# A graph layer on one core: eleven half groups' source rows are made from one-hots and products instead of being gathered

**Trace summary.** How to read it: one execution, slowest core, us unless ns; L and a number is a source line. 1 busy time by engine, 2 the same in 40 slices (tenths; PEclk the granted TensorE clock), 3 DMA queues, 4 the chain that set the end, 5 groups by cost and what they waited for, 6 DMA issues and landing times. The chain is left out here.

```text
span 2452.7 us, 20099 instructions
## 1 busy us (share of the span) xinstructions
PE 985.3 (40%) x5708; PEld 434.4 (18%) x5708; DVE 1015.2 (41%) x1546; ACT 551.1 (22%) x530; POOL 1738.8 (71%) x1675
## 2 busy tenths in 40 slices
PE   5343333333333333333333333333333300577776
PEld 4111000101000000011000011010010100566662
DVE  3233322222222222223222223222223299799897
ACT  1000000000000000000000000000000098899975
POOL 7777777777777777777777777777777710688763
PEclk8655555555555555555555555555555555899998
DMA  8666455554555555554455544577754499888832
GB/s 232 158 153 163 122 125 129 122 122 122 122 122 131 129 124 121 124 122 122 124 125 125 125 121 122 153 204 202 205 122 122 105 339 389 277 295 290 275 107 105
DMA packets 247388, 398.27 MB, mean 162 GB/s; under 512 B 66782, under 2 KB 132124, under 8 KB 234736
## 3 DMA queue, kind: packets, MB, share of 16 engines
q1 hardware_dynamic: 141417, 284.10, 38.5%
q0 software_dynamic: 50048, 51.30, 11.3%
q10 hardware_dynamic: 55819, 61.63, 9.3%
HBM read 292.33 MB, written 104.56 MB: 162 GB/s over the span
## 5 line engine op out<-in xcount | busy, mean ns | idle before, releaser
L401 POOL DMA_INDIRECT rows<-p_table,src_idx x1496 | 1411.5, 943 | 456.0 <-issue 456.0
L450 PE MATMUL xg_ps<-ident,rows 128*128 128x128 f32 x564 | 246.3, 465 | 951.6 <-DMA rows<-p_table,src_idx 945.5
L577 ACT ACTIVATE z_sb<-z_ps 128x512 f32<-128x512 f32 x196 | 116.7, 596 | 1756.0 <-PE z_ps L474 1700.8
L727 DVE TENSOR_TENSOR z_sb<-z_sb,xg_ps 128x512 f32<-128x512 f32 x141 | 96.9, 687 | 984.7 <-PE xg_ps L450 956.3
L474 PE MATMUL z_ps<-into_z,with_w 128*64 128x512 f32 (+1 forms) x784 | 380.2, 1072 | 4.8 <-DMA into_z<-e_main 4.8
L450 PEld LDWEIGHTS xg_ps<-ident,rows 128*128 128x128 f32 x564 | 97.7, 186 | 1284.7 <-DMA rows<-p_table,src_idx 1041.1
L1044 POOL TENSOR_TENSOR h_buf<-h_buf,s_all 128x1536 f32<-128x1536 f32 x66 | 223.3, 3428 | 59.5 <-ACT h_buf L1015 59.5
L699 DVE TENSOR_TENSOR into_z<-d_in,node_ps 84x1024 f32<-84x1024 f32 x196 | 235.1, 1200 | 36.2 <-DMA d_in<-dst_f 36.2
L450 PE MATMUL q_ps<-ident,rows 128*128 128x128 f32 x186 | 75.7, 458 | 231.2 <-DMA rows<-p_table,src_idx 227.6
L729 DVE BATCH_NORM_STATS2 stats<-z_sb 128x512 f32 (+1 forms) x196 | 135.7, 692 | 56.8 <-DVEq L724 29.7
L1055 PE MATMUL sum_ps<-near,h_rows 128*64 128x76 f32 x3128 | 119.4, 233 | 63.5 <-DVE agg L1109 59.8
(11 more groups left out here) (150 smaller groups left out, 730.2 us busy)
## 6 DMA issues: line engine op xcount, KB each, us to landing
s_all<-edge_mem SPq DMA_DIRECT2D x102, 768.0 KB, 6.9
d_in<-dst_f SPq DMA_DIRECT2D x97, 672.0 KB
edge_mem<-z_sb ACTq DMA_DIRECT2D x97, 512.0 KB, 5.0
into_z<-e_main SPq DMA_DIRECT2D x98, 336.0 KB
near<-near_mem SPq DMA_DIRECT2D x65, 456.0 KB, 4.3
near_mem<-near_one SPq DMA_DIRECT2D x97, 304.0 KB, 3.2
rows<-p_table,src_idx POOLq DMA_INDIRECT x1496, 3.9
agg<-edge_mem SPq DMA_DIRECT2D x8, 768.0 KB, 7.7
```

Of the source, the lines that this page charges most:

```text
L401: gp.indirect_dma_start(out=to[0:size.tile, t, h, :], out_offset=None, in_=table, in_offset=bass.IndirectOffsetOnAxis(ap=which, axis=0)).t ...
L450: mm = pe.transpose(xg_ps[s][:, t * size.tile:(t + 1) * size.tile], rows[s][0:size.tile, t, :, :].rearrange("p h f -> p (h f)"), ident[0:s ...
L577: act.activation(z_sb[s][:, 0:size.half], z_ps[s % 2][:, 0:size.half], ACT.Copy).then_inc(e_copied, 1)
L727: v.tensor_tensor(z, z, xg_ps[s][:, part], ALU.add).then_inc(z_copied, 1)
```

**Timings so far.**

| | us |
|---|---|
| median of 3 runs | 2455.11 |
| lowest and highest run | 2453.25, 2455.11 |
| profiled execution, its own time | 2454.61 |
| span of the profiled execution | 2452.7 |
| busy in the span: POOL | 1738.8 |
| DVE | 1015.2 |
| PE | 985.3 |
| ACT | 551.1 |

**Reference program.**

```python
total_edge  = concatenate([x[src], x[dst], edge_attr], axis=-1)      # 200000 x 169
nbr_filter  = sigmoid(bn(total_edge @ W1.T + b1, g1, bt1))            # 200000 x 64
nbr_core    = softplus(bn(nbr_filter, g2, bt2))
agg         = segment_sum(nbr_filter * nbr_core, dst, 12500)
new_node    = x + bn(agg, g3, bt3)
out         = layernorm(x + new_node)
```

**Change tried.** For 11 half groups, POOL issues no gathers. Their source rows (64 features of 512 edges) are made in SBUF and PSUM over 14 groups each, from group 24 to 177. SP fetches the half group's 512 `src` numbers, the same to all partitions. DVE casts them to floats (`copy_src`) and copies them to a PSUM bank (`row_ps`). Then, for each of the 98 node numbers that a partition holds, DVE compares the 512 numbers with it (`make_hot_of`, one `tensor_scalar` of 128x512 into one of four buffers), and PE multiplies the 128 nodes' table rows with this one-hot (`product`), even nodes into output lanes 0 to 63 and odd ones into lanes 64 to 127 of one bank, all 49 of each summed there. Each of the 154 groups carries seven such pairs. ACT copies the sum to SBUF (`copy_unit`), and the group that needs it (39, 53, ... 179) adds it within `z_of`, with one more matmul; this group has four gathers instead of eight, and DVE adds the gathered half only.

With it, `turn` uses two PSUM banks in place of four from group 20 on, the twenty early fetches become seven from pair 80 on and thirteen from pair 91 on, DVE's groups are written out one by one, and POOL (after group 15) and ACT (after group 23) branch on `flag` too.

```diff
+RUN = 7
+UNIT_GROUPS = NODES_OF_P // RUN
+UNITS = 11
+MADE_FROM = 24
+MADE_TO = MADE_FROM + UNITS * UNIT_GROUPS
+USED_IN = [MADE_FROM + (u + 1) * UNIT_GROUPS + 1 for u in range(UNITS)]
+MADE_IN = dict(zip(USED_IN, range(UNITS)))
+TWO_BANKS_FROM = 20
+SHARED_GATHERS = 16
...
+            spare = [agg[:, n * HALF:(n + 1) * HALF] for n in range(12)]
+            src_int, src_row = spare[0].bitcast(I32), spare[1:3]
+            v_hots, made_sb = spare[3:7], spare[10:12]
+            row_ps = xg_ps[3]
+            made_ps = [q_ps[1][:].rearrange("p b w -> p (b w)"), xg_ps[2][:]]
+            FETCHES = [*range(EARLY, EARLY + 7), *range(EARLY), *range(EARLY + 7, EARLY + C_SLOTS)]
+            FETCHES_BEFORE, LATE_AT = 7, 91
...
+                def src_of(u):
+                    if u > 0:
+                        sp.wait_ge(row_copied, ROWS_COPIED + 2 * (u - 1) + 1)
+                    at = (USED_IN[u] * 2 + u % 2) * HALF
+                    sp.dma_start(src_int, src_rows[:, at:at + HALF].partition_broadcast(P)).then_inc(row_in, 16)
+
                 def load(j, s, bases, general):
...
+                    if isinstance(j, int) and LATE_AT <= j and FETCHES_BEFORE + 2 * (j - LATE_AT) < EARLY + C_SLOTS:
+                        if j == LATE_AT:
+                            sp.wait_ge(e_copied, USED_IN[-1] + 1)
+                        for n in range(2):
+                            if FETCHES_BEFORE + 2 * (j - LATE_AT) + n < EARLY + C_SLOTS:
+                                fetch_ahead(FETCHES_BEFORE + 2 * (j - LATE_AT) + n)
...
             def _(gp):
-                def gather(g, size, table):
+                def gather(g, size, table, halves=(0, 1)):
...
-                        for h in range(2):
+                        for h in halves:
...
+                gp.iota(nodes[:], [[1, NODES_OF_P]], base=0, channel_multiplier=NODES_OF_P, allow_small_or_imprecise_dtypes=True).then_inc(made, 1)
                 gp.wait_ge(p_stored, 16 * BLOCKS)
-                for g in range(X_GROUPS, GROUPS):
+                for g in range(X_GROUPS, SHARED_GATHERS):
                     gather(g, FULL, p_table)
...
+                def all_groups(general):
+                    for g in range(SHARED_GATHERS, GROUPS):
+                        if g in MADE_IN and not general:
+                            gather(g, FULL, p_table, (1 - MADE_IN[g] % 2,))
+                        else:
+                            gather(g, FULL, p_table)
...
+                gp.wait_ge(flag_set, 1)
+                spread = gp.value_load(flag[:], min_val=0, max_val=1)
+                with gp.If(spread > 0):
+                    all_groups(True)
+                with gp.Else():
+                    all_groups(False)
...
-                def turn(g, s, turns, size):
+                def turn(g, s, turns, size, general):
...
+                    elif general or g < TWO_BANKS_FROM:
+                        pe.wait_ge(z_copied, g - S + 1)
                     else:
-                        pe.wait_ge(z_copied, g - S + 1)
+                        pe.wait_ge(z_copied, g - 1)
...
                     mm.then_inc(turned, 1)
+                    if not general and isinstance(g, int) and MADE_FROM <= g < MADE_TO:
+                        for n in range(RUN):
+                            product((g - MADE_FROM) * RUN + n)
+
+                def product(n):
+                    u, node = divmod(n, NODES_OF_P)
+                    block, pair_of = divmod(node // 2, PAIRS)
+                    odd = node % 2
+                    hots = v_hots[n % len(v_hots)]
+                    pe.wait_ge(v_hot, V_HOTS + n + 1)
+                    if node == 0 and u >= 2:
+                        pe.wait_ge(unit_copied, UNITS_COPIED + u - 1)
+                    pe.matmul(made_ps[u % 2][odd * F:(odd + 1) * F, :], both_out[block][:, pair_of, 1, odd * F:(odd + 1) * F], hots,
+                              start=(node < 2), stop=(node >= NODES_OF_P - 2)).then_inc(multiplied, 1)
...
-                pe.wait_ge(made, 3)
+                pe.wait_ge(made, 4)
...
+                        if g in MADE_IN:
+                            u, made_half = MADE_IN[g], MADE_IN[g] % 2
+                            pe.matmul(to[(1 - made_half) * F:(2 - made_half) * F, :], with_w[s][:, 1 - made_half, :],
+                                      into_z[s][:, 1 - made_half, :], start=True, stop=True)
+                            lanes = to[made_half * F:(made_half + 1) * F, :]
+                            pe.matmul(lanes, with_w[s][:, made_half, :], into_z[s][:, made_half, :], start=True, stop=False)
+                            pe.wait_ge(unit_copied, UNITS_COPIED + u + 1)
+                            pe.matmul(lanes, fold[:, 0:F], made_sb[u % 2], start=False, stop=True).then_inc(e_ready, 1)
...
+                def copy_unit(u):
+                    act.wait_ge(multiplied, MULTIPLIED + (u + 1) * NODES_OF_P)
+                    act.activation(made_sb[u % 2], made_ps[u % 2], ACT.Copy).then_inc(unit_copied, 1)
...
+                def make_hot_of(n):
+                    u, node = divmod(n, NODES_OF_P)
+                    if node == 0:
+                        v.wait_ge(row_copied, ROWS_COPIED + 2 * u + 1)
+                        if n > 0:
+                            v.wait_ge(v_hot, V_HOTS + n)
+                        v.tensor_copy(row_ps, src_row[u % 2]).then_inc(row_copied, 1)
+                        v.wait_ge(row_copied, ROWS_COPIED + 2 * u + 2)
+                    if n >= len(v_hots):
+                        v.wait_ge(multiplied, MULTIPLIED + n - len(v_hots) + 1)
+                    v.tensor_scalar(v_hots[n % len(v_hots)], row_ps, nodes[:, node:node + 1], None, ALU.is_equal).then_inc(v_hot, 1)
+
+                def copy_src(u):
+                    v.wait_ge(row_in, ROWS_IN + 16 * (u + 1))
+                    if u >= 1:
+                        v.wait_ge(row_copied, ROWS_COPIED + 2 * u)
+                    v.tensor_copy(src_row[u % 2], src_int).then_inc(row_copied, 1)
...
+                    for n in hots[:4]:
+                        make_hot_of(n)
                     v.wait_ge(e_copied, g + 1)
...
+                    for n in hots[4:]:
+                        make_hot_of(n)
...
-                    with v.Fori(2, GROUPS // S - 1) as i:
-                        for s in range(S):
-                            group(i * S + s, s, i, FULL, general)
+                    if general:
+                        with v.Fori(2, GROUPS // S - 1) as i:
+                            for s in range(S):
+                                group(i * S + s, s, i, FULL, True)
+                    else:
+                        for g in range(2 * S, COUNTED):
+                            group(g, g % S, g // S, FULL, False)
```

More of the change, by code:

```diff
@@ L46 @@
 REACH = Q_ROWS
+NODES_OF_P = N_PAD // P
+RUN = 7
[7 more added lines that the diff above has]
+SHARED_GATHERS = 16
 class Halves:
@@ L599, in four @@
                         copy_z(g, s, i, FULL)
+                        if not general and g + 1 in MADE_IN:
+                            copy_unit(MADE_IN[g + 1])
                         load_q(s, i + 1, bases)
@@ L608, in _ @@
                     load_q(s, 0, bases)
-                for i in range(R_TURN):
+                for i in range(MADE_FROM // S):
                     four(i)
+                act.wait_ge(made, 4)
+                act.wait_ge(flag_set, 1)
+                spread = act.value_load(flag[:], min_val=0, max_val=1)
+                with act.If(spread > 0):
+                    for i in range(MADE_FROM // S, R_TURN):
+                        four(i, True)
+                with act.Else():
+                    for i in range(MADE_FROM // S, R_TURN):
+                        four(i)
                 for g in range(R_TURN * S, GROUPS):
@@ L678, in _ @@
                 v.wait_ge(iota_set, 1)
+                v.wait_ge(made, 4)
                 def near_of(j, s, turn):
@@ L711, in make_hot @@
                         v.sem_inc(hot_ready, 1)
+                def make_hot_of(n):
[14 more added lines that the diff above has]
+                    v.tensor_copy(src_row[u % 2], src_int).then_inc(row_copied, 1)
                 def group(g, s, turn, size, general):
                     lead = 1 if general else 2
+                    making = not general and size is FULL and isinstance(g, int) and MADE_FROM <= g < MADE_TO
+                    hots = range((g - MADE_FROM) * RUN, (g - MADE_FROM + 1) * RUN) if making else ()
                     if isinstance(g, int) and g + lead == GROUPS:
@@ L726, in group @@
                         v.wait_ge(turned, g + 1)
-                        v.tensor_tensor(z, z, xg_ps[s][:, part], ALU.add).then_inc(z_copied, 1)
+                        turned_rows = xg_bank(g, s, general)
+                        if not general and g in MADE_IN:
+                            gathered = slice((1 - MADE_IN[g] % 2) * F, (2 - MADE_IN[g] % 2) * F)
```

(7 more changed lines are left out.)

51 lines of the change are left out of this document (36 added, 15 removed).

**Outcome.** New time over old: 0.9783, so faster.

The changed kernel takes 2401.69 us (median of 4 executions, 2398.02 to 2403.66), the kernel before beside it on the same chip 2454.88 (2453.25 to 2455.11): a ratio of 0.9783, 95% interval 0.9766 to 0.98. The medians are 53.2 us apart. The profiled execution of the changed kernel took 2400.09 us, 54.5 less than that of the kernel before. The forecast was 48.5 less, 2406.5.

The account below looks back on a forecast made before the run. POOL's gathers were taken to bound stage 1: -54.9 + 0.2 (iota) + 4.0 (branch) + 2.2 (casts) = -48.5 us, giving 2406.5 us by the median; own range 2400 to 2416, 8-in-10 range 2398 to 2430.

Parts of the forecast that it names:

- What bounds: Stage 1: POOL's gathers, 1.248 us from start to start, set the time, with "issue" as their only releaser.
- the -54.9 of the forecast: POOL's path in stage 1: four gathers fewer in each of 11 groups, 44 x 1.248 = 54.9 us less.
- POOL's additions: On POOL's path: an iota of 98 columns, 0.2 us, and a flag load with a branch, 4.0 us.
- The branch: POOL between groups 15 and 16: flag load and branch cost 4.0 us, taken from DVE's idle time at stage 3.
- The lower bound: POOL's flag load and branch could cost 0 us if its queue hides them behind the gather in execution.
- Casts: DVE's 11 SBUF-to-SBUF casts of `copy_src` slow POOL's gathers by 0.2 us each, 2.2 together, bounds 0 and 5.6.
- the rule that the prediction sets it beside: DVE and GpSimd share SBUF ports; copies, casts and `tensor_scalar` with SBUF operands take both and block POOL's descriptor generation.
- One-hots: DVE's 1078 one-hots, row in PSUM, cost POOL's gathers 0; on DVE 0.73 us long, 0.67 start to start.
- The room of 1.9 us a group: DVE in the making groups: 7.75 us of work against a mean of 9.63 that POOL takes.
- PE and its clock: PE in the products' stretch: 10.3 us a group at 1.2 GHz, 5.6 at 2.4; mean clock 0.6 to 0.9, below its limit.
- Slack, start and end: Stage 1: some 30 us of slack hides shortened groups; waiting for the fourth `made` and SP's late fetches cost 0.
- the forecast's own range: Whole kernel: 2400 us with all low bounds of the terms, 2416 with all high ones.

**Why the prediction was right, and where its terms were off.**

**What bounds.** POOL's stream of gathers, each worth 1.248 us, with "issue" as the only releaser. Shown: leaving 44 out alone gives 53.6 us, and the -54.9 of the forecast lies within that interval. The profiles of the changed kernel and of the one before show 1.3 us lost at the border of the stages: the last gather starts 53.88 us earlier, the first sigmoid 52.55, as PE's sequencer is named for 1.54 us ahead of it in place of 0.28. That it has nothing to do with the making is shown by the kernel with gathers left out, which has the same gap:

```profile
1915.22 11.02 ACT L842 ACTIVATE agg<-agg,bn 128x1536 f32<-128x1536 f32 x7 [1.55 <-PEq L179]
```

The kernel with all gathers kept has 0.27 us there. What sets the gap stays open, and it isn't the number of gathers alone: it is 1.54 to 1.90 us in the kernels with 44 and 56 gathers fewer, and 0.27 to 0.35 in those with 60, 64 and 68 fewer.

**POOL's additions.** The iota took 0.23 us and moved the first gather by 0.18; the forecast had 0.2. The branch was the term that missed: 4.0 us forecast, none measured, in the changed kernel and by itself. The step that failed is that POOL's gap would be like DVE's of the earlier trace rows. The lower bound, a load and a branch hidden behind the gather in execution, is what the rows look like; that POOL's sequencer runs ahead of its gathers is my reading of it and wasn't tried by itself. What DVE's 4.00 us were also stays open.

**Casts.** 2.2 us forecast, 0.26 measured: two gathers of eleven stretched, by 0.06 and 0.20 us. The row that this was scaled from had a cast of three times the columns; nine of the eleven short ones left their gathers alone.

The rows tell the two kinds apart by which instruction was first. The cast at 655.41 was under way for 0.23 us when its gather began, and the one at 1602.23 for 0.09; these gathers grew by 0.06 and 0.20 us, each by the rest of the cast less 0.13. The other nine casts began within their gather, or at most 0.01 us before it. So the 0.2 us a cast was about the right price for a cast that comes just ahead of a gather, and that only two of eleven came first is luck: in the kernel with ten one-hots a group and 16 units five of the 16 casts did, and their gathers took 1.03 to 1.13 us. The order isn't all of it, as two of these 16 began some 0.5 us into their gather and lengthened it too, to 1.03 and 1.07 us, and as the long cast of the earlier trace rows began 0.35 us into the gather that it stretched. With the one-hots' row in SBUF the order shows too: the 96 gathers that met only a one-hot under way at their start grew by 0.17 us on average, the 157 that met only one that began within them by 0.05. Most of the 120 us lie in gathers that met several one-hots, and how these add up stays open. The second stretched gather of the earlier trace rows had a `tensor_tensor` of two SBUF tensors beside it, which is neither a copy, a cast nor a `tensor_scalar`; only the first bears on the rule that the prediction sets it beside.

**One-hots.** They cost POOL nothing, as forecast from the kinds of their operands, and the kernel with its row in SBUF shows that this was the deciding choice: 0.11 us for each of 1078 otherwise. The Trainium skill (SBUF — State Buffer, section "Who interferes with whom") lets a DVE instruction with at most one SBUF input, outside the two-port modes, leave GpSimd alone; the 944 ns of the changed kernel's mean gather agree. On DVE they took 740 ns, and 2.71 us for four, so 0.66 from start to start; the forecast had 0.73 and 0.67. DVE was busy for 234.67 / 300 x 9.63 = 7.5 us a group; the forecast, from start to start, had 7.75. The timeline of one group, which answers to the earlier trace rows:

```profile
900.90 0.69 DVE L870 TENSOR_TENSOR z_sb<-z_sb,xg_ps 128x512 f32<-128x512 f32 x1 [0.96 <-PE xg_ps L526]
901.63 0.69 DVE L872 BATCH_NORM_STATS2 stats<-z_sb 128x6 f32<-128x512 f32 x1
902.24 2.05 DVE L839 TENSOR_SCALAR agg<-q_ps,nodes 128x512 f32<-128x512 f32 x3
904.21 1.20 DVE L815 TENSOR_TENSOR into_z<-d_in,node_ps 84x1024 f32<-84x1024 f32 x1
905.33 2.71 DVE L839 TENSOR_SCALAR agg<-q_ps,nodes 128x512 f32<-128x512 f32 x4
...
912.08 0.69 DVE L870 TENSOR_TENSOR z_sb<-z_sb,xg_ps 128x512 f32<-128x512 f32 x1 [4.03 <-PE xg_ps L526]
```

DVE still stands idle for 4.03 us until the next transpose comes. The room of 1.9 us a group is confirmed from outside too: at 0.66 each, three more one-hots fill it, and ten a group ran with DVE at 298.53 of 300 us.

**PE and its clock.** The granted clock was 0.86 in the stretch, within the 0.6 to 0.9 that was forecast, and 0.51 behind the products. PE was busy for 210.32 / 300 x 9.63 = 6.8 us a group, between the 5.6 and 10.3 worked out at the two levels. The clock was 0.94 with one lane half, 0.95 with nine and 1.00 with ten, so PE never became the bound in any of them. PE's busy time alone doesn't order these: two buffers had 0.99 with PE busy for 223.52 us, one lane half 0.94 with 256.83. One reading under this step was off: PE was busy for 3.61 of the 4 us before the rise, not 3.37, as the row leaves out what ended before 85 us. The step doesn't hang on it.

**Slack, start and end.** The shortened groups cost nothing: POOL waited for PE for 0.9 us in three places. That "issue" would be the only releaser was wrong by these 0.9 us. Waiting for the fourth `made` and SP's late fetches cost nothing that shows: with all gathers kept the kernel stands 0.9 us beside the one before, inside what can be told. Stages 2 to 4 took 483.45 us from the first sigmoid to the end of the span, before 485.3. These 1.85 us are within what two executions of one kernel differ by, and unexplained.

**The sum, against the profiled executions.** 44 gathers less are -54.9; the iota +0.2; the casts +0.3; and about +0.5 more, as the gathers are 0.0006 us further apart than before (0.0004 without the casts' share). That gives the 53.88 us at the last gather. The border took 1.3 and the later stages gave 1.85, so 54.4, where 54.5 were measured. Of the forecast's error of 6.0 us (4.8 by the medians), 4.0 are the branch and 1.9 the casts; the rest nearly cancels. Both terms erred to the same side, so the measured time stands near the lower bound of the forecast's own range, 2400.

**What stays open.** The changed kernel's four executions span 5.6 us, and those with two buffers 7.0, where the kernels with nine and ten one-hots span 0.4 to 1.1. The latter have a clock of 0.95 to 1.00 and the changed kernel 0.86, but two buffers have 0.99, so the clock doesn't explain it.

**What to carry to other kernels.**

Where one queue sets the time, price a change by what it puts into and takes out of that queue, and give the work to an engine that only waits for it. That engine's room can be filled to the last one-hot, but not past it: ten a group gained 73 to 78 us, eleven gained nothing, with DVE's busy share the same in both, so go up to the limit in steps and look at the engine that sets the time. Beside POOL's gathers, keep the large operand of a `tensor_scalar` in PSUM even where SBUF makes it faster, and judge by the mean of the gathers, since their median doesn't show the harm.

**What the runs showed of the hardware.**

- A load of a flag and a branch in POOL's stream, between two gathers, left the gap at 0.30 us; on DVE, at the start of stage 3 of the kernel before, 4.00 us stood at a branch.
- A 128x512 one-hot takes 740 ns with its row in PSUM and 476 ns with it in SBUF, but the second costs the gathers 0.11 us each.
- A 128x512 cast in SBUF (0.41 us) that was under way for 0.09 us when a gather began lengthened it by 0.20 us; of the nine that began later or at the same moment none lengthened a gather in the changed kernel.
- A DVE that waited for PE for 310 us of the making stretch lost the kernel nothing, and one with 298.4 of 300 us busy could mean either no stall of POOL (ten) or 112 us of it (eleven): near the limit POOL's count of gathers in the stretch, 241 or 222, tells them apart.
